# The opening of a group-normalised column-attention kernel: first pair's z, q and k by column on three engines, second pair's projections ahead of the first transposed scores, dummy matmuls in gaps

## Chip, cores and metric

One Trainium2 chip with two dies of four cores each. The program runs on all 8 cores at once; each has its own 32 of the 256 columns of x and reads all of x for the group statistics. The metric is the device time of the slowest core in microseconds (us).

## What is computed

`x` is 1 x 256 x 256 x 256 in fp32 (rows s, columns i, channels c). The output is `x` plus an attention over the rows of each column, with 8 heads of 32 channels, on a group-normalised `x`:

```python
def _gn(v, G=32, eps=1e-5):                      # over all rows and columns, 32 groups of 8 channels
    g = v.reshape(B_, H_, W_, G, C_ // G)
    m, s = mean(g, axis=(1, 2, 4)), var(g, axis=(1, 2, 4))
    return ((g - m) / sqrt(s + eps)).reshape(v.shape)

m_norm = (m - mu) * rsqrt(var + EPS) * ln_w + ln_b          # per row and column, over the channels
q, k, v = heads(m_norm @ wq.T), heads(m_norm @ wk.T), heads(m_norm @ wv.T)
gate = sigmoid(heads(m_norm @ wg.T + bg))                   # q, k, v, gate times the mask
logits = einsum('bihqd,bihkd->bihqk', q, k) / sqrt(d)       # masked
o = einsum('bihqk,bihkd->bihqd', softmax(logits), v) * gate
out = x + transpose(o @ wo.T + bo)
```

## The kernel before, in words

The five engines each run one instruction list, written out by hand and tied to the others by semaphores; what an engine does next is the order of that list. `build_msa` (from line 62) holds all of it: SyncE's queue from 290, POOL from 425, ScalarE from 590, VectorE from 746, PE from 991.

**Statistics.** 64 tiles of 1 MB (`xs`, 12 buffers, line 308) bring all of x. VectorE takes `bn_stats` of each (759), POOL makes deviation and square (473, 475), PE sums them over the tiles (`sum_moments`, 1019 to 1027). The weights are loaded, transposed, folded with `ln_w` and split into a high and a low part in between. Then VectorE reduces the moments (771), POOL takes the power -1/2 (491), and PE broadcasts scale and shift to all partitions (1050, 1053); ScalarE copies the scale out of PSUM (685), VectorE the shift (780).

**Pairs.** A core has 32 columns of i, in 16 pairs. For a pair, `xt` (rows x 2 columns x 256 channels, 512 KB) is loaded (`load_x`, 302) and scaled and shifted into `xn`. VectorE takes row statistics (`row_statistics`, `row_aggregate`); POOL turns the variance into a root and the mean into its negative (`make_rstd`, 513 to 516, three operations); then `z = (xn - mean) * rstd`. For pairs 0 and 1 the scaling and z are VectorE's (`normalise_x`, `normalise_rows`), from pair 2 on POOL's (`scale_x`, `shift_x`, `make_z`).

**Jobs.** `run_job` (1067) is a piece of PE work that fills one PSUM bank, with its drain on other engines: `zt` transposes z; `q`, `k`, `g`, `v`, `out` multiply by a weight in three passes of high and low parts (`PASSES`). Job number 0 or 1 is one half of the output channels (both columns of the pair), for `v` and `out` a column. ScalarE drains the high part (`drain_hi`, 597 and 599) or the gate (605), VectorE the low part or v (`drain`, 846, 850, 855). `held` in `run_job` makes a job wait until the bank's last user is drained; `BANK` and `FIRST_BANK` say which bank.

**Stacks.** q and k are needed with their heads in rows of 97 or 99 partitions. `stack_group` (287) copies one of four head groups with three DMAs of 128 KB; for pair 0 SyncE issues groups 0 and 1 of q and 0 to 2 of k, POOL the rest; from pair 1 on SyncE issues all 24. q's stacks wait until both q jobs are drained, k's until both k jobs are.

**Scores.** For each of 32 sets (a set is a column) there are four units of two heads' scores. `run_sm` (1126) makes scores whose maximum VectorE takes (`maxes`, 821); after four units `split_shift` (828 to 837) and a DMA (`send_shift`, 625) put the maxima into `qs`. `run_st` (1149) makes transposed scores with the shift in them, ScalarE takes the exponential (617), `run_weighted` and `run_sums` multiply with v and sum (POOL adds halves first, 552). In the body for a pair the transposed scores of its even set interleave with the scores of its odd set, and so on, with the jobs of later pairs between the units.

**The opening** runs from the reduction of the moments to the first body. On PE: `keep_warm(36)`, both transposes of pair 0, `keep_warm(6)`, q, k, v, g of pair 0 (two jobs each), first and second scores of set 0, the transposes of pair 1, third and fourth scores, q of pair 1; then the first body, which has k, v and g of pair 1. `keep_warm(n)` (1059) is n matmuls of 128x256 whose result nobody reads. On SyncE's queue: the rows of ones and of the mask, the load of pair 1's x, stacks of q and of k of pair 0, the load of pair 2's x.

## Time and profile before

| | |
|---|---|
| three runs | 765.81, 768.26 and 760.47 us; median 765.81 |
| profiled execution | span 762.0 us on its slowest core (core 3); the eight spans 739.1 to 762.0 |
| own time of the profiled execution | not listed apart from the three; their median stands 3.8 us above its span |
| busy share of the span | PE 80%, weight loads 68%, VectorE 73%, POOL 57%, ScalarE 32% |

The span is the time from the first to the last instruction of a core in one profiled execution; the time of a run is that of the slowest core with what lies around the span. A share of busy time is a mean over the statistics stage (28% of the span), the opening (7%) and the body, which have different limits.

### The profile page before, as it was taken

To read this page: it belongs to the slowest core of one execution; us is meant where nothing else is said; L and a number is where in the kernel's file an instruction comes from. 1 tells how busy PE (TensorE), PEld (TensorE's weight loads), DVE (VectorE), ACT (ScalarE), POOL (GpSimd) and SP (SyncE) were. 2 spreads that over 40 slices of the span, in tenths; PEclk is the share of its full clock that TensorE was granted. 3 is DMA by queue.
4 is the path that set the end of the run, shared out by engine and by line. 5 is a ranking of instruction groups with operands and counts; after the bars stand their busy time and mean duration, and the time that the engine had idled before them with its cause. 6 is when DMAs were issued, how large, how long until landed. Compare 5 with 4: busy or idle time off the path is not lost.

```text
span 762.0 us, 16236 instructions; the slowest of 8 cores (739.1 to 762.0 us)
## 1 busy us (share of the span) xinstructions
PE 605.9 (80%) x5026; PEld 517.7 (68%) x5026; DVE 557.8 (73%) x1130; ACT 244.3 (32%) x315; POOL 433.1 (57%) x437
## 2 busy tenths in 40 slices
PE   0084666444467699999999999999999998999985
PEld 0083555434456587888878878888788777888754
DVE  4777777768766466776877878888679777887764
ACT  0000121000002143444444544454344544544432
POOL 2031222211111446778778878898688787985573
PEclk9999999999997678888899999999999999999999
DMA  8999999999911764858568677587496775955822
GB/s 258 319 332 335 333 327 335 344 333 343 333 55 51 172 149 108 189 122 219 129 162 220 147 208 196 146 234 176 120 227 156 186 186 144 243 147 144 229 76 73
DMA packets 66074, 156.35 MB, mean 205 GB/s; under 512 B 10940, under 2 KB 17372, under 8 KB 57788
## 3 DMA queue, kind: packets, MB, share of 16 engines
q1 hardware_dynamic: 60072, 151.57, 70.1%
q10 hardware_dynamic: 5488, 2.56, 1.2%
q0 software_dynamic: 432, 1.18, 0.7%
q8 instruction: 44, 0.72, 0.4%
q14 instruction: 38, 0.31, 0.1%
HBM read 93.95 MB, written 10.47 MB: 137 GB/s over the span
## 4 chain that ended last, share of the span: by engine, by line
PE 46%; SPq 19%; DMA 17%; DVE 6%; POOL 4%; issue 4%; ACT 3%; ACTq 0%; DVEq 0%; POOLq 0%
PE psum L1089 14%; DMA xs<-x_groups 12%; SPq L308 11%; PE psum L1126 7%; PE psum L1149 7%; PE psum L1110 5%; PE psum L1100 5%; SPq L287 4%; PE psum L1164 3%; POOL key_sums L552 3%; DMA ks<-stage_k 3%; PE psum L1180 2%; ACT probs L617 2%; PE psum L1081 2%; SPq L295 2%
## 5 line engine op out<-in xcount | busy, mean ns | idle before, releaser
L821 DVE TENSOR_REDUCE psum<-psum 128x2 f32<-128x512 f32 x256 | 164.8, 689 | 65.3 <-PE psum L1126 63.4
L759 DVE BATCH_NORM_STATS2 gn_stats<-xs 128x6 f32<-128x512 f32 x256 | 158.2, 681 | 60.6 <-DMA xs<-x_groups 60.0
L552 POOL TENSOR_TENSOR key_sums<-probs 128x1024 f32<-128x1024 f32 x62 | 148.1, 2388 | 60.6 <-ACT probs L617 60.6
L617 ACT ACTIVATE probs<-psum 128x1024 f32<-128x1024 f32 x128 | 131.3, 1027 | 115.7 <-PE psum L1149 115.6
L1025 PE MATMUL psum<-tile_dev,mean_weight 128*128 128x8 f32 x128 | 36.4, 358 | 105.2 <-POOL tile_square L475 105.2
L1025 PEld LDWEIGHTS psum<-tile_dev,mean_weight 128*128 128x128 f32 x128 | 32.8, 317 | 109.6 <-issue 109.6
L1126 PE MATMUL psum<-ks,qs 97*128 97x256 f32 x512 | 89.6, 297 | 14.0 <-DMA ks<-stage_k 11.3
L1126 PEld LDWEIGHTS psum<-ks,qs 97*128 97x128 f32 x512 | 78.2, 200 | 24.2 <-issue 19.0
L1149 PE MATMUL psum<-qs,ks 99*128 99x256 f32 x512 | 85.6, 291 | 4.5 <-DMA qs<-shift 2.6
L473 POOL TENSOR_SCALAR tile_dev<-gn_stats,gn_pilot 128x8 f32<-128x8 f32 x64 | 19.8, 309 | 112.4 <-DVE gn_stats L759 105.6
L1149 PEld LDWEIGHTS psum<-qs,ks 99*128 99x128 f32 x512 | 72.7, 198 | 6.9 <-issue 6.3
L1164 PE MATMUL psum<-probs,v 128*32 128x256 f32 x1024 | 70.4, 394 | 0.0
L544 POOL TENSOR_TENSOR og_lo<-og,og_hi 128x512 fp32r<-128x512 f32 x31 | 39.8, 1285 | 22.5 <-ACT og_hi L633 22.5
L1164 PEld LDWEIGHTS psum<-probs,v 128*32 128x32 f32 x1024 | 30.5, 112 | 19.9 <-issue 7.7
L540 POOL TENSOR_TENSOR og<-og_raw,rsum_all 128x512 f32<-128x512 f32 x31 | 39.9, 1286 | 6.8 <-DMA rsum_all<-rsum_rows 6.8
L1180 PE MATMUL psum<-key_sums,pick 128*32 128x128 f32 x992 | 40.5, 282 | 3.4 <-POOL key_sums L552 3.0
L501 POOL TENSOR_TENSOR xn<-xt,gn_scale_row 128x1024 f32<-128x1024 f32 x14 | 33.4, 2385 | 15.6 <-PE psum L1081 15.6
L599 ACT ACTIVATE stage_k<-psum,bias_k 128x512 fp32r<-128x512 f32 x32 | 22.1, 689 | 59.7 <-PE psum L1089 59.7
L1110 PE MATMUL psum<-w_hi_o,og_hi 128*128 128x256 f32 x128 | 37.8, 295 | 3.6 <-DVE og_lo L987 1.8
L1180 PEld LDWEIGHTS psum<-key_sums,pick 128*32 128x32 f32 x992 | 27.9, 112 | 18.2 <-issue 10.3
L864 DVE SCALAR_TENSOR_TENSOR xb<-psum,keep,xb 128x256 f32<-128x256 f32 x64 | 27.9, 477 | 16.7 <-PE psum L1110 16.7
L597 ACT ACTIVATE zt_hi<-psum 128x512 fp32r<-128x512 f32 x32 | 19.1, 597 | 63.4 <-PE psum L1081 63.4
(143 smaller groups left out, 1380.3 us busy)
## 6 DMA issues: line engine op xcount, KB each, us to landing
xs<-x_groups SPq DMA_DIRECT2D x64, 1024.0 KB, 27.3
ks<-stage_k SPq DMA_DIRECT2D x189, 128.0 KB, 3.5
qs<-stage_q SPq DMA_DIRECT2D x186, 128.0 KB, 2.4
xt<-x_own SPq DMA_DIRECT2D x16, 512.0 KB, 5.8
xb<-x_own SPq DMA_DIRECT2D x16, 512.0 KB, 4.1
rsum_all<-rsum_rows SPq DMA_DIRECT2D x31, 256.0 KB, 3.5
out<-xb SPq DMA_DIRECT2D x15, 512.0 KB, 4.2
rsum_rows<-rsum ACTq DMA_DIRECT2D x31, 64.0 KB, 2.5
```

The costliest lines, as they stand in the source:

```text
L308: sp.dma_start(xs[:, j % STAT_BUFFERS, :], x_groups[j]).then_inc(s_stat_x[j % STAT_BUFFERS], 16)
L552: nc.gpsimd.tensor_tensor(key_sums[:, m, :, :], probs[:, m, 0, :, :], probs[:, m, 1, :, :], ALU.add)\
L617: nc.scalar.activation(probs[:, unit // 2, unit % 2, :, :].rearrange("p g q -> p (g q)"), scores.rearrange("p b n -> p (b n)"), ACT.Exp).t ...
L759: last = nc.vector.bn_stats(gn_stats[:, j, n, :], xs[:, j % STAT_BUFFERS, n * STAT_CHUNK:(n + 1) * STAT_CHUNK])
L821: nc.vector.tensor_reduce(neg_max[:, :, unit + 4 * h], sm_psum[:, h, :].rearrange("p (q k) -> p q k", q=NQ), X, ALU.max, negate=True).then ...
L1025: nc.tensor.matmul(psum[:, 6, 64:64 + STAT_VALUES], mean_weight[:, :], tile_dev[:, b], start=first, stop=last_tile)
L1089: last = nc.tensor.matmul(ps, w[:, c, number * P:(number + 1) * P], zt[b][:, c, :], start=(n == 0), stop=(n == 5))
L1110: last = nc.tensor.matmul(ps[:, q * C:(q + 1) * C], ogt[number][a][:, m, q * P:(q + 1) * P], w[:, m, :], start=(n == 0), stop=(n == 5))
L1126: last = nc.tensor.matmul(sm_psum[:, h, q * S:(q + 1) * S], qs[par][0:ROWS_MAX, head, col * S + q * P:col * S + (q + 1) * P], ks[par][0:RO ...
L1149: last = nc.tensor.matmul(scores[:, g // 2, (g % 2) * S:(g % 2 + 1) * S], ks[par][0:ROWS_ALL, 4 * m + g, col * S + k * P:col * S + (k + 1) ...
L1164: last = nc.tensor.matmul(o_psum[32 * g:32 * g + 32, m * S:(m + 1) * S], vt[par][:, col, k, h:h + HEAD_DIM], probs[:, m, k, g, :], start=( ...
L1180: last = nc.tensor.matmul(sum_psum[32 * g:32 * g + 32, :], pick[:, 2 * m + q, :], key_sums[:, m, g, q * P:(q + 1) * P], start=(m == 0 and ...
```

## The change

**First pair by column.** For pair 0 a job `zt`, `q` or `k` of number 0 or 1 is now a column with all channels, and no longer a half of the channels with both columns (`by_column`). VectorE scales and shifts column 0, POOL column 1; ScalarE copies the shift out of PSUM as well as the scale. VectorE takes statistics, variance plus epsilon and z of each column, POOL only the power. The `q` and `k` jobs of a column need only that column's transposes; so does `v`.

**Second pair.** Its x goes to a buffer of its own (`xt_second`, over spent weight buffers), loaded behind statistics tile 50, and is normalised there by POOL (`normalise_second`, `make_rstd(1)`, `make_z(1)`). The load of pair 2 takes the place that pair 1's had, and waits for the scaling of pair 0 alone. On PE its transposes come ahead of the first scores; v and g stand between the scores of set 0; q and k follow the fourth scores. The first body no longer has jobs of pair 1. ScalarE sends the first shift ahead of the drains of pair 1's q and k.

**Banks, rstd.** Pair 0 and 1 have banks of their own in the table; a seventh job bank is the one that the dummies and the weighted sums write. For all pairs `make_rstd` is one operation of POOL instead of three: VectorE adds epsilon, z subtracts the mean.

**Dummies.** `keep_warm(5)` behind the sums of tiles 57 to 62 (six times); 28 instead of 36 behind the broadcasts; 10 instead of 6 ahead of the first q.

```diff
+FIRST_BANK = {("q", 0, 0): 2, ("k", 0, 0): 3, ("q", 1, 0): 4, ("k", 1, 0): 5, ("v", 0, 0): 6, ("v", 1, 0): 0,
...
+def by_column(kind, pair):
+    return pair == 0 and kind in ("zt", "q", "k")
...
             def load_x(pair):
-                if pair >= 1:
-
-                    sp.wait_ge(s_affine, 2 * pair - 1)
+                if pair == 2:
+
+                    sp.wait_ge(s_first_scaled[0], 1)
+                    sp.wait_ge(s_first_scaled[1], 1)
+                elif pair >= 3:
+
+                    sp.wait_ge(s_affine, 2 * pair - 3)
...
+                elif j == 50:
+
+                    sp.wait_ge(s_w_transposed, 4)
+                    sp.dma_start(xt_second[:, :, :, :], x_cols[:, :, 2:4, :]).then_inc(s_x_second, 16)
...
-            load_x(1)
+            load_x(2)
...
+            nc.gpsimd.tensor_tensor(second_column, xt[:, :, 1, :], gn_scale_row[:, :].unsqueeze(1).to_broadcast([P, NQ, C]),
+                                    ALU.mult).then_inc(s_first_scaled[1], 1)
...
+            for i in range(2):
+                pool.wait_ge(s_first_var[i], 1)
...
-                nc.gpsimd.tensor_scalar(row_rstd[:, :], row_mv[:, :, 1], LN_EPS, None, ALU.add).then_inc(s_row_rstd, 1)
-                nc.gpsimd.tensor_scalar(row_minus[:, :], row_mv[:, :, 0], -1.0, None, ALU.mult).then_inc(s_row_rstd, 1)
-                pool.wait_ge(s_row_rstd, 3 * pair + 2)
...
-            make_rstd(0)
+            normalise_second()
+            make_rstd(1)
+            make_z(1)
             pool.wait_ge(s_ones_set, 64)
             pool.wait_ge(s_drained["q"], 2)
             stack_group(pool, "q", 0, 2, s_stack_pool[2])
-            make_rstd(1)
...
+            drain_hi("g", 0, 1, 1)
+            drain_hi("g", 1, 1, 1)
             for g in range(4):
                 wait_stacked(act, 0, g, 0)
             send_shift(0, 0, 0)
+            drain_hi("q", 0, 1, 1)
+            drain_hi("q", 1, 1, 1)
+            drain_hi("k", 0, 1, 1)
+            drain_hi("k", 1, 1, 1)
...
+                if j == STAT_TILES - 7:
+                    pe.wait_ge(s_w_hi, 5)
+                    pe.wait_ge(s_w_lo, 5)
+                if STAT_TILES - 7 <= j < STAT_TILES - 1:
+                    keep_warm(5)
...
+                        pe.wait_ge(s_drained["zt"], number + 1)
+                        for m in range(NM):
+                            n = 0
+                            for c in range(NC):
+                                for a, b in PASSES:
+                                    w = (w_hi, w_lo)[a][kind]
+                                    last = nc.tensor.matmul(ps[:, m * S:(m + 1) * S], w[:, c, m * P:(m + 1) * P],
+                                                            zt[b][:, c, number * S:(number + 1) * S],
...
-            keep_warm(36)
+            keep_warm(28)
             run_job("zt", 0, 0, 0, 0)
+            keep_warm(10)
+            run_job("q", 0, 0, 0, 0)
             run_job("zt", 1, 0, 0, 0)
-            keep_warm(6)
-            run_job("q", 0, 0, 0, 0)
+            run_job("k", 0, 0, 0, 0)
+            run_job("v", 0, 0, 0, 0)
             run_job("q", 1, 0, 0, 0)
-            run_job("k", 0, 0, 0, 0)
             run_job("k", 1, 0, 0, 0)
-            run_job("v", 0, 0, 0, 0)
             run_job("v", 1, 0, 0, 0)
             run_job("g", 0, 0, 0, 0)
             run_job("g", 1, 0, 0, 0)
-            run_sm(0, 0, 0, 0, 0)
-            run_sm(0, 0, 0, 0, 1)
             run_job("zt", 0, 0, 1, 0)
             run_job("zt", 1, 0, 1, 0)
+            run_sm(0, 0, 0, 0, 0)
+            run_job("v", 0, 0, 1, 0)
+            run_sm(0, 0, 0, 0, 1)
+            run_job("v", 1, 0, 1, 0)
             run_sm(0, 0, 0, 0, 2)
+            run_job("g", 0, 0, 1, 0)
             run_sm(0, 0, 0, 0, 3)
+            run_job("g", 1, 0, 1, 0)
             run_job("q", 0, 0, 1, 0)
             run_job("q", 1, 0, 1, 0)
+            run_job("k", 0, 0, 1, 0)
+            run_job("k", 1, 0, 1, 0)
...
-                if left >= 1:
+                if left >= 1 and not first:
                     run_job("v", 0, pair, 1, par)
```

How the instructions stand on VectorE, from the shift of the group normalisation on, before (`stage_q_57` is the high part of q, `_58` the low part):

```order
L780 COPY gn_shift_row<-psum 128x256
L789 TENSOR_TENSOR xn<-xt,gn_scale_row 128x1024
L792 TENSOR_TENSOR xn<-xn,gn_shift_row 128x1024
L806 BN_STATS row_stats<-xn 128x6 x4
L812 MEMSET wait_carrier 128x1
L814 BN_AGGR row_mv<-row_stats 128x2 x4
L799 TENSOR_SCALAR xn<-xn,row_minus,row_rstd 128x256 x4
L846 TENSOR_TENSOR zt_lo<-psum,zt_hi 128x512 x2
L789 TENSOR_TENSOR xn<-xt,gn_scale_row 128x1024
L792 TENSOR_TENSOR xn<-xn,gn_shift_row 128x1024
L850 SCALAR_TENSOR_TENSOR stage_q_58<-psum,bias_q,stage_q_57 128x512 x2
L806 BN_STATS row_stats<-xn 128x6 x4
```

The same stretch now (`_59` and `_60` are the high and low part of q, `_61` and `_62` of k; `xn_second` is pair 1):

```order
L853 TENSOR_TENSOR xn<-xt,gn_scale_row 128x2x256
L857 TENSOR_TENSOR xn<-xn,gn_shift_row 128x2x256
L864 BN_STATS row_stats<-xn 128x6 x2
L868 BN_AGGR row_mv<-row_stats 128x2 x2
L873 TENSOR_SCALAR row_rstd<-row_mv 128x2
L864 BN_STATS row_stats<-xn 128x6 x2
L868 BN_AGGR row_mv<-row_stats 128x2 x2
L873 TENSOR_SCALAR row_rstd<-row_mv 128x2
L880 TENSOR_SCALAR xn<-xn,row_mv,row_rstd 128x256 x4
L933 TENSOR_TENSOR zt_lo<-psum,zt_hi 128x2x256
L937 SCALAR_TENSOR_TENSOR stage_q_60<-psum,bias_q,stage_q_59 128x256 x2
L933 TENSOR_TENSOR zt_lo<-psum,zt_hi 128x2x256
```

The copy of the shift and the two passes over 1024 columns are gone; passes over half as much, statistics in two parts, and z stand there, and q of column 0 is drained ahead of the transposes of column 1. What follows now is k and v of column 0, pair 1's row statistics, and only then q of column 1.

PE around the first scores (`ks_46`, `qs_44` are the stacks of the even pairs), before, from the last matmul of g of pair 0 to the second pair's first q:

```order
L1089 MATMUL psum<-zt_hi,w_lo_g 128x512
L1126 MATMUL psum<-ks_46,qs_44 128x256 x8
L1081 MATMUL psum<-ident,xn 128x128 x8
L1126 MATMUL psum<-ks_46,qs_44 128x256 x8
L1089 MATMUL psum<-zt_hi,w_hi_q 128x512
```

The same place now, from the last matmul of g of pair 0 to v of pair 1:

```order
L1207 MATMUL psum<-zt_hi,w_lo_g 128x512
L1199 MATMUL psum<-ident,xn_second 128x128 x8
L1244 MATMUL psum<-ks_46,qs_44 128x256 x4
L1218 MATMUL psum<-w_hi_v,zt_hi 128x256
L1218 MATMUL psum<-w_lo_v,zt_hi 128x256
L1218 MATMUL psum<-w_hi_v,zt_lo 128x256
```

The transposes of pair 1 moved from behind the second scores to ahead of the first, and v of pair 1 came from the first body to stand behind them.

SyncE's queue at the end of the statistics, before:

```order
L325 DMA bo_row<-bo 128x256
L308 DMA xs<-x_groups 128x2048 x2
L302 DMA xt<-x_own 128x2x512
L308 DMA xs<-x_groups 128x2048 x19
L365 DMA mask_rows<-mask_t 32x256
L371 DMA qs_44<-ones_rows 3x4096
```

The same place now:

```order
L349 DMA bo_row<-bo 128x256
L332 DMA xs<-x_groups 128x2048 x2
L326 DMA xt<-x_own 128x2x512
L332 DMA xs<-x_groups 128x2048 x6
L355 DMA xt_second<-x_own 128x2x512
L332 DMA xs<-x_groups 128x2048 x13
L393 DMA mask_rows<-mask_t 32x256
L399 DMA qs_44<-ones_rows 3x4096
```

A load of 512 KB, pair 1's x, now stands between the tiles, with 13 of them behind it.

## Rows read from the trace of the kernel before

**Rows 1.** Spans and mean granted clock of two cores
```profile
core 1: 755.2 us, clock 0.979
...
core 3: 762.0 us, clock 0.948
```
**Rows 2.** Windows: span, busy PE, PEld, DVE, ACT, POOL, then clock, DMA share, GB/s
```profile
180.00:190.00 10.00, 4.26 (x18) 4.07 (x18) 8.15 (x14) 0.00 (x0) 1.74 (x7) 1.00 0.99 344
```
**Rows 3.** Timeline of DVE: start, us, line, operation [idle before <- releaser]
```profile
209.20 10.06 DVE L759 BATCH_NORM_STATS2 gn_stats<-xs 128x6 f32<-128x512 f32 x16 [0.68 <-DMA xs<-x_groups]
...
221.83 0.17 DVE L771 TENSOR_REDUCE gn_moments<-psum 128x2 f32<-128x16 f32 x1 [2.49 <-PE psum L1027]
...
226.55 1.22 DVE L789 TENSOR_TENSOR xn<-xt,gn_scale_row 128x1024 f32<-128x1024 f32 x1 [0.31 <-DVE gn_shift_row L780]
...
229.21 1.40 DVE L806 BATCH_NORM_STATS2 row_stats<-xn 128x6 f32<-128x256 f32 x4
...
233.15 1.38 DVE L799 TENSOR_SCALAR xn<-xn,row_minus,row_rstd 128x256 f32<-128x256 f32 x4 [2.02 <-POOL row_rstd L516]
...
243.53 0.75 DVE L850 SCALAR_TENSOR_TENSOR stage_q<-psum,bias_q,stage_q 128x512 fp32r<-128x512 f32 x1 [0.83 <-ACT stage_q L599]
```
**Rows 4.** Timeline of POOL: the power, and a pass of 128x512
```profile
232.00 1.05 POOL L516 TENSOR_TENSOR row_rstd<-row_rstd,minus_half 128x4 f32<-128x4 f32 x1
...
304.32 1.29 POOL L540 TENSOR_TENSOR og<-og_raw,rsum_all 128x512 f32<-128x512 f32 x1
```
**Rows 5.** Timeline of PE: first broadcast, dummies, first q matmul
```profile
223.66 1.19 PE L1050 MATMUL psum<-indicator,gn_rstd 128*128 128x256 f32 x2 [1.95 <-POOL gn_rstd L491]
...
236.27 1.63 PE L1062 MATMUL psum<-w_hi_q 128*128 128x256 f32 x6
...
238.26 0.76 PE L1089 MATMUL psum<-zt_hi,w_hi_q 128*128 128x512 f32 x1 [0.36 <-DVE zt_lo L846]
```
**Rows 6.** Timeline of SyncE's queue: issues of the stacks
```profile
244.36 4.42 SPq L287 DMA_DIRECT2D qs<-stage_q  x6
...
248.87 7.12 SPq L287 DMA_DIRECT2D ks<-stage_k  x9
...
271.47 7.71 SPq L287 DMA_DIRECT2D qs<-stage_q  x12
```
**Rows 7.** Timeline of PE: scores L1126, transposed scores L1149
```profile
255.80 1.19 PE L1126 MATMUL psum<-ks,qs 97*128 97x256 f32 x4 [3.66 <-DMA ks<-stage_k]
...
263.60 1.36 PE L1126 MATMUL psum<-ks,qs 97*128 97x256 f32 x4 [0.54 <-DVE psum L821]
...
273.46 0.70 PE L1149 MATMUL psum<-qs,ks 99*128 99x256 f32 x4
...
289.50 0.80 PE L1126 MATMUL psum<-ks,qs 97*128 97x256 f32 x4
```
**Rows 8.** Windows as in rows 2: core 3 twice, then core 0
```profile
256.00:260.00 4.00, 1.68 (x7) 1.42 (x8) 1.30 (x2) 0.00 (x0) 0.00 (x0) 0.50 1.06 218
...
305.00:338.00 33.00, 33.00 (x289) 28.12 (x288) 24.24 (x53) 14.67 (x19) 25.57 (x19) 0.81 0.62 151
...
305.00:338.00 33.00, 32.77 (x310) 27.76 (x309) 27.69 (x60) 16.61 (x22) 29.18 (x22) 1.00 0.73 177
```
**Rows 9.** Chain that ended last, a DMA; page's part 6, landing
```profile
252.14 6.93 DMA ks<-stage_k
...
ks<-stage_k SPq DMA_DIRECT2D x189, 128.0 KB, 3.5
```
**Rows 10.** Timeline of DVE, line 828: core 0 twice, core 3 twice
```profile
324.27 0.17 DVE L828 CAST max_parts<-psum 128x16 fp32r<-128x16 f32 x1
...
353.19 0.17 DVE L828 CAST max_parts<-psum 128x16 fp32r<-128x16 f32 x1
...
331.75 0.17 DVE L828 CAST max_parts<-psum 128x16 fp32r<-128x16 f32 x1
...
364.44 0.17 DVE L828 CAST max_parts<-psum 128x16 fp32r<-128x16 f32 x1
```

235 lines of the change are left out of this document (154 added, 81 removed).

## The prediction

> **What bounds the kernel now.** I read the spans of the cores first: the slowest ran 762.0 us, core 1 of the same die 755.2 [rows 1]. All later times are of the slowest core, in us from its start, where no other core is named. Then the busy time by stage. Up to about 209 the core streams 64 statistics tiles at 344 GB/s with its DMA engines 0.99 busy, while PE is under half busy [rows 2]: memory bounds that stage. From the second pair on PE is busy 33.00 of 33 us [rows 8], so PE bounds the body. Between the two lies the opening, where no engine is full: VectorE reduces the moments at 221.83 and the first scores wait until 255.80 [rows 3, 7]. The timelines show one thing after the other: scale, shift, row statistics, a power on POOL, z, transposes, q, and then SyncE's queue, which issues 6 DMAs of q in 4.42 us and 9 of k in 7.12, the k ones when the q ones are out [rows 3 to 6]. PE idles 3.66 us ahead of the first scores, and its clock is at 0.50 then [rows 7, 8].
>
> **The load that moves.** The second pair's x (512 KB) was loaded after the statistics; now it stands behind tile 50, inside the stage that memory bounds. 0.524 MB at 344 GB/s [rows 2] is +1.5 us. Nothing covers it. The 10.06 us in which VectorE works off the last four tiles without a wait [rows 3] would, if they stayed where they are; but they start when the first of the four has landed, and the same stream brings it. Ends: 0 and 1.6; I take 1.5. The third pair's load takes the old place and is early: free.
>
> **The dummy matmuls in the statistics.** Five after each of six tiles, about 1.1 us at the cold rate of 213 ns (six took 1.63 us with their tail [rows 5]), beside waits of PE that leave it more than half idle [rows 2]. They can bring a clock that is up for the last sums of moments and the two broadcasts of scale and shift (1.19 us for the first [rows 5]): half of these, some 1.0 us of it on the path. Ends: 0 (the records grant 1.00 in that stage already [rows 2]) and 1.7. I take 1.0; it is inside the next sum.
>
> **z, q and k by column.** Before, from the start of the scaling at 226.55 to z at 234.53: two passes of 1.22, statistics of 1.40, aggregation, three POOL operations with the power of 1.05 last, and z of 1.38 [rows 3, 4]. Now VectorE takes column 0 in passes of about 0.65, and POOL column 1 in two of 1.29, its price for 128x512 [rows 4]. VectorE no longer waits for its own copy of the shift either, so with the 1.0 of the dummies it starts at 224.3. POOL's column is ready at 227.0, and so is VectorE's variance of column 0; the statistics of column 1 end at 228.3; the power (two values; I take 0.8, at most the 1.05 of four) runs beside them. z of column 0 is ready at 229.1, of column 1 at 229.9: 5.4 and 4.6 us earlier. Transposes and their two copies put the first q job at 231.3, against 238.26 [rows 5]. A job costs the same as before (12 x 256 columns for 6 x 512: 6 x 512 / 0.81 / 2.4 GHz = 1.6 us, 1.3 at 1.00). But the second half of q now stands behind k and v of column 0 on PE (three jobs), and behind the second pair's row statistics (1.4 and an aggregation) on VectorE: q is out of PSUM at 239.9, against 244.28 [rows 3]. Gain at q: 4.4. Ends: 2.4 (no gain from the dummies, and without the 1.0 us that six cold matmuls cost the old q job) and 5.4.
>
> **SyncE's queue.** Its first six DMAs still wait for both halves of q and its nine of k follow; 4.42 and 7.12 stay [rows 6]. So the first scores come 4.4 earlier, at 251.4 before the load's 1.5. POOL's six stacks follow its new work for pair 1 (two passes, a power, z) and still end before SyncE's: free.
>
> **The second pair's jobs.** Its v and g (four jobs) leave the first body and stand among the first scores, its k two places earlier. From the first to the fourth scores it was 7.80 us [rows 7]. Now three jobs and three scores stand there, at a clock that starts at 0.50: 1.1 + 2.6 + 1.1 + 2.0 + 0.5 + 1.3 = 8.6, so +0.8. Ends: -1.7 (clock up at once; then the landings of k bound, about 6.1) and +3.1 (cold throughout, 3 x 3.6). From the fourth scores to the first transposed scores it was 9.86 [rows 7]; now five jobs and two scores of 0.55: 9.1, so -0.8. Ends: -1.4, and +1.0 if the drains of q, now behind the shift rows on ScalarE, come late.
>
> **The first body.** From there to the third set's first scores it was 16.04 us [rows 7], and four jobs (6.4 us) are gone from it. PE alone would need 9.6. But something else is late next: the stacks of pair 1. SyncE needs 7.71 for 12 DMAs of q, 0.5 for a load, 2.4 for the first three of k [rows 6], and a landing of 3.5 [rows 9]. It starts when q of pair 1 is drained, 2.0 us ahead of the first transposed scores before and some 0.4 ahead now. That makes 13.7, so -2.3 and not -6.4. With a landing of 6.93, as on the chain [rows 9], it is 17.1 and the term is +1.1. I take -1.4, nearer to the median landing. The exponentials and maxima (about 2 us a unit) and POOL's key sums end at some 12.5, hidden below that.
>
> **The rest.** POOL loses two small operations a pair and VectorE gains one; neither bounds the body [rows 8]: 0.
>
> **The sum** against the profiled execution: +1.5 - 4.4 + 0.8 - 0.8 - 1.4 = -4.3, a span of 757.7 for 762.0. The times shown have a median of 765.81, 3.8 above the span; that is carried over: 765.8 - 4.3 = 761.5.
>
> **A rule weighed.** In 305 to 338 core 3 was granted 0.81 and core 0, of the same die, 1.00 [rows 8]. A pair took core 3 32.69 us and core 0 28.92 [rows 10]: that level costs 3.8 us a pair, about what the whole change wins. The Trainium skill, "TensorE: Matmul & The Clock Gate", Part 1, says that a die is held to 13/16 of its clock once three of its cores run dense matmuls. By that rule dummies on every core are the wrong thing to add; it would also put core 0 at 0.81, and the row does not agree. By the rule all pairs would take 32.7 us in both kernels and the sum would stand as it is; by the rows the level comes to some cores for some time. I leave it as it was.
>
> **The rivals.**
> Slower: the dummies bring the 0.81 level to the slowest core for longer. Place: from the end of the statistics on; price: 3.8 us a pair [rows 10]; from two more pairs on it eats the gain, and with three the time is 765.8 - 4.3 + 11.4 = 773. For: core 3 has that level in the body, on top of a late start. Against: core 0 ran the same 42 dummies and was at 1.00.
> Little: the queue takes what the opening wins. Stacks of pair 1 land late (+1.1 in place of -1.4) and the scores run cold (+3.1 in place of +0.8): 765.8 + 0.5 = 766, and 764 if one of the two holds. For: a landing of 6.93 us on the chain [rows 9]. Against: the median landing is half of it.
> Much: the terms fall at their good ends, or the lighter POOL shows in the body: some 5 us more, 756.5. For: POOL is busy 29.18 of 33 us on core 0 [rows 8]. Against: PE is busy 32.77 there.
> Not as it says: the clock does not rise before the broadcasts and only the split by column works: 762.5, within the forecast.
>
> **How the numbers follow.** Forecast (a gain of 2 to 7) 0.50, little 0.22, much 0.18, slower 0.10. A measurement of this kernel tells about 1%, here 7.7 us, from no change. Faster by more needs 758.1: most of "much" and an edge of the forecast, 0.21. Slower by more needs 773.5: half of "slower" and the tail of "little", 0.07. Within 1%: 0.72. The terms' ends add to -9.3 and +4.8 about the old time; with the clock's level behind it I take 755.0 to 769.5 and leave out the tail of the slow rival.
>
> **What would show it.** In the new profile: VectorE reduces the moments about 1 us later than 221.83 (1.5 less what the clock gives); z of column 0 is ready about 8 us behind that; q is out of PSUM 18 to 19 us behind it (22.4 before [rows 3]); the first scores stand 30 behind it (34.0 before); fourth scores to first transposed scores take near 9; and PE waits for the stacks of k ahead of the third set's scores. Wrong would be: statistics that end no later; scores that wait for v or g; PE waiting for the shift rows; or pairs of the body that take another time at the same clock.

## The result, and the profile after

The changed kernel takes 772.93 us (median of four runs, 771.44 to 777.14) beside 766.38 for the kernel before: ratio 1.016, 95% interval 1.0105 to 1.0215. A second group of runs gave 773.68 and 1.0149 (1.0106 to 1.0192). A run in which the cores of one die show a lower granted clock than the others and take longer is slow, and the ratios use the fast runs alone, which is why 1.016 is not the quotient of the two medians (1.009). The forecast was 761.5, with 755.0 to 769.5 as its range: the change makes the kernel slower, by 1 to 2%, and the forecast said faster.

The spans first, and each core's mean granted clock (core 7 is the slowest). No core has the low mean clock that core 3 had before [rows 1].

```profile
core 0: 758.6 us, clock 0.984
core 1: 767.8 us, clock 0.973
...
core 7: 769.9 us, clock 0.973
```

VectorE in the opening, core 7. The reduction of the moments stands 2.60 us behind the last statistics, as before. Column 0's z ends 9.5 us behind the reduction. Column 1's z, the same two instructions of 128x256, takes 4.87 us where column 0's took 0.73, and the first `zt_lo`, for which q waits, can only follow at 237.81:

```profile
223.22 0.17 DVE L835 TENSOR_REDUCE gn_moments<-psum 128x2 f32<-128x16 f32 x1 [2.49 <-PE psum L1124]
...
226.84 0.69 DVE L853 TENSOR_TENSOR xn<-xt,gn_scale_row 128x512 f32<-128x512 f32 x1 [1.66 <-ACT gn_scale_row L746]
227.76 1.45 DVE L857 TENSOR_TENSOR xn<-xn,gn_shift_row 128x512 f32<-128x512 f32 x1 [0.23 <-ACT gn_shift_row L749]
...
231.95 0.73 DVE L880 TENSOR_SCALAR xn<-xn,row_mv,row_rstd 128x256 f32<-128x256 f32 x2
233.02 4.87 DVE L880 TENSOR_SCALAR xn<-xn,row_mv,row_rstd 128x256 f32<-128x256 f32 x2 [0.33 <-POOL row_rstd L533]
237.81 0.68 DVE L933 TENSOR_TENSOR zt_lo<-psum,zt_hi 128x512 fp32r<-128x512 f32 x1
```

POOL on the same core. Its two passes for the second pair (L556, L559) cover just that time; its z of the second pair (L573) takes 4.86 us, and only then come its stacks:

```profile
226.88 1.79 POOL L524 TENSOR_TENSOR xn<-xt,gn_scale_row 128x512 f32<-128x512 f32 x1 [1.96 <-ACT gn_scale_row L746]
228.81 1.54 POOL L528 TENSOR_TENSOR xn<-xn,gn_shift_row 128x512 f32<-128x512 f32 x1
...
232.89 2.37 POOL L556 TENSOR_TENSOR xn_second<-xt_second,gn_scale_row 128x1024 f32<-128x1024 f32 x1
235.40 2.34 POOL L559 TENSOR_TENSOR xn_second<-xn_second,gn_shift_row 128x1024 f32<-128x1024 f32 x1
...
250.59 4.86 POOL L573 TENSOR_SCALAR xn_second<-xn_second,row_mv,row_rstd 128x256 f32<-128x256 f32 x4 [0.18 <-POOL row_rstd L565]
255.39 3.42 POOL L307 DMA_DIRECT2D qs<-stage_q  x6
```

SyncE's queue on that core. q's transfers start 26.9 us behind the reduction, where before it was 22.5 [rows 3, 6]:

```profile
250.13 3.93 SPq L307 DMA_DIRECT2D qs<-stage_q  x6
254.16 8.87 SPq L307 DMA_DIRECT2D ks<-stage_k  x9
```

PE on that core: the first q job, the second pair's transposes, the first scores, which stand 35.1 us behind the reduction (34.0 [rows 3, 7]):

```profile
238.64 0.55 PE L1189 MATMUL psum<-zt_hi,w_hi_q 128*128 128x256 f32 x1 [4.00 <-DVE zt_lo L933]
...
255.59 1.07 PE L1199 MATMUL psum<-ident,xn_second 128*128 128x128 f32 x8 [2.66 <-POOL xn_second L573]
258.33 1.19 PE L1244 MATMUL psum<-ks,qs 97*128 97x256 f32 x4 [1.67 <-DMA ks<-stage_k]
```

In the body a pair can no longer be done in 28.9 us at the granted clock of 1.00: the shortest of its middle periods is about 30.1. POOL's z in the groups by line, the kernel before (calls | busy us, mean ns of one | idle us before them):

```profile
L523 POOL TENSOR_SCALAR xn<-xn,row_minus,row_rstd 128x256 f32<-128x256 f32 x56 | 30.4, 554 | 2.5 <-POOL row_rstd L516 2.5
```

and the changed kernel:

```profile
L573 POOL TENSOR_SCALAR xn<-xn,row_mv,row_rstd 128x256 f32<-128x256 f32 x56 | 67.8, 1223 | 2.5 <-POOL row_rstd L565 2.5
```

The table sets the stretches of the traces beside each other, read off VectorE's timeline. "Statistics end" is the start of the memset of `max_parts`, "opening" the time from there to the first `split_shift`, and P1, P2 and so on, the periods, are the times from each second split to the next; "P3 to 14" is the mean of the twelve middle periods. The numbers are means of the eight cores, in us. "Mean core" is the mean of the eight spans over the runs of a kernel that its ratio uses, less the same for the kernel before in its group of runs; it is steadier than the slowest core alone.

| kernel | ratio of the slowest core (95%) | mean core | statistics end | opening | P1 | P2 | P3 to 14 |
|---|---|---|---|---|---|---|---|
| before | 1 | 0 | 218.7 | 45.9 | 31.8 | 30.6 | 29.92 |
| before again (`g13_before`) | | | 221.1 | 45.7 | 31.1 | 29.7 | 29.82 |
| changed | 1.016 (1.0105, 1.0215) | | 219.5 | 49.5 | 31.8 | 32.0 | 30.30 |
| changed again (`g14_after`) | 1.0149 (1.0106, 1.0192) | +13.5 | 224.2 | 49.9 | 31.8 | 31.4 | 30.37 |
| `e1_z_add` | 1.0149 (1.0095, 1.0203) | +10.9 | 219.0 | 50.7 | 31.4 | 32.5 | 29.93 |
| `e2_before_sub` | 1.0155 (1.0108, 1.0203) | +14.6 | 219.0 | 46.0 | 31.6 | 31.0 | 30.96 |
| `e3_z_sub_own` | 1.0198 (1.0144, 1.0252) | +15.6 | 219.1 | 49.9 | 31.9 | 31.8 | 30.53 |
| `e4_z_add_mv` | 1.0160 (1.0115, 1.0206) | +11.7 | 220.0 | 51.1 | 31.6 | 31.1 | 29.94 |
| `e5_pool_after_z` | 1.0025 (0.9982, 1.0068) | +6.1 | 220.3 | 44.1 | 31.6 | 31.9 | 30.38 |
| `e6_no_stat_dummies` | 1.0117 (1.0013, 1.0220) | +11.6 | 220.4 | 49.8 | 32.3 | 30.7 | 30.26 |
| `e7_q_first` | 1.0162 (1.0084, 1.0240) | +15.2 | 220.2 | 52.7 | 32.5 | 31.8 | 30.56 |
| `e8_vg_body` | 1.0139 (1.0053, 1.0225) | +13.9 | 219.9 | 49.4 | 33.6 | 31.8 | 30.33 |
| `f9_z_and_wait` | 1.0109 (1.0071, 1.0147) | +6.4 | 223.8 | 45.0 | 31.9 | 31.0 | 30.15 |
| `e10_filler` | 1.0153 (1.0096, 1.0209) | +10.3 | 223.6 | 49.1 | 31.7 | 31.7 | 30.01 |
| `f11_stack_first` | 1.0064 (1.0028, 1.0099) | +4.7 | 222.7 | 43.7 | 31.9 | 32.4 | 30.07 |
| `f12_dummies` | 1.0032 (1.0002, 1.0062) | +2.6 | 224.1 | 42.9 | 32.2 | 30.7 | 29.83 |
| `g15_late_load` | 0.9997 (0.9971, 1.0023) | +0.5 | 223.6 | 42.8 | 32.3 | 30.5 | 30.04 |
| `g16_no_stat_dummies` | 1.0041 (1.0006, 1.0076) | +2.8 | 222.2 | 42.8 | 31.8 | 32.1 | 30.13 |
| `h17_load_behind` | 0.9995 (0.9970, 1.0020) | -0.2 | 222.3 | 42.7 | 31.8 | 30.7 | 29.88 |
| `h18_load_behind_plain` | 1.0078 (1.0050, 1.0107) | +2.2 | 222.8 | 42.8 | 32.2 | 32.3 | 30.18 |

So the loss is found in stretches. From the first two traces the mean span grows by 10.5 us (751.6 to 762.1): statistics +0.8, opening +3.6, P2 +1.4, twelve middle periods of +0.38 each 4.6. From the two traces taken beside each other it grows by 16.4 (751.4 to 767.8): +3.1, +4.2, P1 +0.7, P2 +1.7, and 12 x 0.55 = 6.6. The first pair of traces makes P1 and P2 look too good: in that trace of the kernel before, cores 2 and 3 ran P1 to P4 at a granted clock near 0.81, 32.2 to 33.1 us each. Its other six cores have 31.3 and 29.9 as means of P1 and P2, close to the 31.1 and 29.7 of `g13_before`.

The second table is the opening in steps, means of the eight cores, in us behind the reduction of the moments; the last two columns are the times from the first scores to the fourth and from there to the first transposed scores.

| kernel | first transposes | first q job | SyncE's q | first scores | to fourth | to transposed |
|---|---|---|---|---|---|---|
| before | 12.86 | 16.16 | 21.83 | 32.89 | 8.03 | 9.16 |
| changed | 9.61 | 15.41 | 26.38 | 34.99 | 10.03 | 9.55 |
| `e5_pool_after_z` | 9.62 | 11.88 | 20.87 | 29.43 | 10.09 | 9.58 |
| `e7_q_first` | 9.61 | 15.41 | 25.31 | 39.27 | 8.93 | 9.61 |
| `e1_z_add` | 9.61 | 15.41 | 26.24 | 38.02 | 8.18 | 9.55 |
| `e10_filler` | 9.61 | 15.41 | 26.08 | 34.17 | 10.45 | 9.55 |
| `f9_z_and_wait` | 9.61 | 11.87 | 20.86 | 32.62 | 7.87 | 9.54 |
| `f11_stack_first` | 9.61 | 11.87 | 20.10 | 29.53 | 9.70 | 9.55 |
| `f12_dummies` | 9.61 | 11.88 | 20.08 | 31.59 | 6.79 | 9.54 |

### The profile page after: what moved, and what is told of

It reads as the page before. It is cut to its first block, busy times and chain, and to the rows that moved or that the text cites. A ratio compares the mean times of both kernels' runs of the same rounds, so it can differ in the third digit from the quotient of the medians.

```text
span 769.9 us, 16339 instructions; the slowest of 8 cores (756.9 to 769.9 us)
## 1 busy us (share of the span) xinstructions
PE 608.7 (79%) x5076; PEld 517.0 (67%) x5076; DVE 562.0 (73%) x1143; ACT 244.7 (32%) x320; POOL 474.5 (62%) x414
## 4 chain that ended last, share of the span: by engine, by line
SPq 31%; PE 27%; POOL 11%; DMA 10%; issue 10%; DVE 6%; ACT 4%; ACTq 0%; DVEq 0%; POOLq 0%
SPq L332 18%; PE psum L1207 7%; SPq L307 7%; PE psum L1267 5%; PE psum L1244 5%; DMA xs<-x_groups 4%; DMA ks<-stage_k 4%; PE psum L1228 4%; POOL key_sums L602 3%; POOL xn L573 3%; ACT probs L678 2%; POOL og_lo L594 2%; PE psum L1218 2%; DMA qs<-shift 2%; SPq L315 2%
## 5 line engine op out<-in xcount | busy, mean ns | idle before, releaser
L573 POOL TENSOR_SCALAR xn<-xn,row_mv,row_rstd 128x256 f32<-128x256 f32 x56 | 67.8, 1223 | 2.5 <-POOL row_rstd L565 2.5
L1282 PE MATMUL psum<-probs,v 128*32 128x256 f32 x1024 | 68.7, 384 | 0.0
L1282 PEld LDWEIGHTS psum<-probs,v 128*32 128x32 f32 x1024 | 30.9, 110 | 18.5 <-issue 8.0
L581 POOL TENSOR_TENSOR xb<-xb,bo_row 128x1024 f32<-128x1024 f32 x16 | 38.2, 2388 | 0.0
```

The costliest lines, as they stand in the source:

```text
L573: last = nc.gpsimd.tensor_scalar(rows[:, r, :], rows[:, r, :], row_mv[:, r, 0:1], row_rstd[:, r:r + 1], ALU.subtract, ALU.mult)
L1282: last = nc.tensor.matmul(o_psum[32 * g:32 * g + 32, m * S:(m + 1) * S], vt[par][:, col, k, h:h + HEAD_DIM], probs[:, m, k, g, :], start=( ...
```

## The experiments

**POOL's z: what makes it dear, and what it costs.** Theory A: the new form of the instruction lengthens the body. Rival B: it lies beside other work. First `e1_z_add`, the changed kernel with the old form:

```diff
+                nc.gpsimd.tensor_scalar(row_minus[:, :], row_mv[:, :, 0], -1.0, None, ALU.mult).then_inc(s_row_rstd, 1)
...
-                    last = nc.gpsimd.tensor_scalar(rows[:, r, :], rows[:, r, :], row_mv[:, r, 0:1], row_rstd[:, r:r + 1],
-                                                   ALU.subtract, ALU.mult)
+                    last = nc.gpsimd.tensor_scalar(rows[:, r, :], rows[:, r, :], row_minus[:, r:r + 1], row_rstd[:, r:r + 1],
+                                                   ALU.add, ALU.mult)
```

> Edit: the changed kernel, but GpSimd's make_z takes a tile row_minus of its own (mean times -1, made by one small GpSimd operation ahead of the power) and the pair of operations ADD, MULT, as the kernel before did; everything else stays. Theory A (GpSimd's make_z in the form SUBTRACT, MULT on row_mv costs 1223 ns an instruction against 554, 2.7 us a pair, and this lengthens the body from 28.9 to 30.1 us a pair): make_z falls to about 0.55 us an instruction, the period of a pair at full clock to 28.9 to 29.2 us, and the time by some 13 to 18 us from 772.9, to about 757 (0.985 to 0.992 of the kernel before). Rival B (the body is longer because the opening hands the queues and banks over in another phase, or because og_lo and the key sums stand otherwise on GpSimd; the cost of make_z lies beside other work): make_z falls as well, but the period stays at 30.1 us and the time between 769 and 773. The opening itself is touched only where the second pair's z stands ahead of the stacks: some 2.6 us less of GpSimd, of which at most 1.7 us can show, since the first scores wait for a stack there.

`e2_before_sub` is the reverse, in the kernel before:

```diff
-                    last = nc.gpsimd.tensor_scalar(xn[:, r, :], xn[:, r, :], row_minus[:, r:r + 1], row_rstd[:, r:r + 1],
-                                                   ALU.add, ALU.mult)
+                    last = nc.gpsimd.tensor_scalar(xn[:, r, :], xn[:, r, :], row_mv[:, r, 0:1], row_rstd[:, r:r + 1],
+                                                   ALU.subtract, ALU.mult)
```

> Edit: the kernel before, with nothing changed but GpSimd's make_z, which subtracts row_mv[:, r, 0:1] (SUBTRACT, MULT) instead of adding row_minus; the small operation that makes row_minus stays, since VectorE's normalise_rows still reads it. Theory A: the period of a pair goes from 28.9 to about 30.1 us, and the time from 766.4 up by 14 to 18 us, to about 782 (1.018 to 1.024). Rival B: within 0.3% of the kernel before, since the operation lies beside other work.

`e3_z_sub_own` has `ALU.subtract` with a tile of its own, `e4_z_add_mv` `ALU.add` with `row_mv`; the latter leaves out the negation, so it adds the mean that z should lose, with the same work:

> Edit: as e1_z_add, but the tile of its own holds the mean itself and make_z subtracts it (SUBTRACT, MULT); so the operation of the changed kernel with the operand's layout of the kernel before. If the operation SUBTRACT is what makes the instruction dear: about 1.22 us an instruction and a time near the changed kernel's 772.9. If it is the operand (a scalar read out of every second place of row_mv, next to the variance): 0.55 us and a time near e1_z_add's.

> Edit: the changed kernel with ADD for SUBTRACT in GpSimd's make_z and the operand row_mv as it is; it computes (x + mean) times rstd for the pairs from the second on, so that part of the computation is changed and the amount of work is not. If the operation is dear: 0.55 us an instruction, and a time near e1_z_add's (some 757). If the operand is: 1.22 us and 772.9. If only the two together are, both this one and e3_z_sub_own read 0.55 us.

POOL's z in the groups by line of `e3_z_sub_own`:

```profile
L575 POOL TENSOR_SCALAR xn<-xn,row_minus,row_rstd 128x256 f32<-128x256 f32 x56 | 67.9, 1223 | 2.5 <-POOL row_rstd L567 2.5
```

and of `e4_z_add_mv`:

```profile
L573 POOL TENSOR_SCALAR xn<-xn,row_mv,row_rstd 128x256 f32<-128x256 f32 x56 | 30.3, 555 | 2.5 <-POOL row_rstd L565 2.5
```

In `e1_z_add` the mean is 554 ns, in `e2_before_sub` 1227. It is the operation: 554 and 555 ns with ADD, 1223 to 1227 with SUBTRACT, whatever the operand. And it costs time. In the kernel before, this edit alone makes the ratio 1.0155; its middle periods are 30.9 to 31.2 on every core, where they were 28.9 at the least and 29.92 as a mean. The periods have a floor that POOL sets: 28.9 with ADD, and with SUBTRACT 30.9 with both small operations of `make_rstd`, 30.3 with one (`e3_z_sub_own`), 30.1 with none (changed). The window of 30 us from 380, core 0 at full clock, in the kernel before (columns as in rows 2):

```profile
380.00:410.00 30.00, 29.49 (x290) 24.78 (x289) 24.53 (x55) 14.47 (x18) 26.04 (x19) 1.00 0.73 184
```

in the changed kernel:

```profile
380.00:410.00 30.00, 29.18 (x286) 24.38 (x284) 24.22 (x54) 14.48 (x18) 27.34 (x17) 1.00 0.73 193
```

and in `e2_before_sub`:

```profile
380.00:410.00 30.00, 28.61 (x279) 23.56 (x279) 23.50 (x53) 13.89 (x17) 27.00 (x19) 1.00 0.67 166
```

What PE waited for in the last, 350 to 470 (line waited at, releaser: us, times, longest us):

```profile
PE psum L1180 <- POOL key_sums L552: 3.4, 8, 0.7
PE psum L1110 <- POOL og_lo L544: 1.0, 3, 0.3
```

POOL's busy time rises from 26.04 to 27.34 and 27.00 us of 30, PE's falls from 29.49 to 29.18 and 28.61, and PE waits for `key_sums` and `og_lo`, which stand behind z on POOL. The size was expected too large in `e1_z_add`: the middle periods did come back to 29.93, worth 4.4 us over twelve of them, but not to 28.9, and the slowest core's time only fell to 768.08, not 757. That is a miss of theory A's number, with two reasons. In the kernel before the floor of 28.9 is often not reached either, so the 1.2 between the floors 28.9 and 30.1 is worth 0.4 to 0.6 a pair (the 2.0 between 28.9 and 30.9 is worth 1.0). And the opening got longer, 50.7 us for 49.5. `e4_z_add_mv` did the same, 51.1. The ratio of `e2_before_sub`, too, is below the 1.018 to 1.024 that was expected.

**A faster instruction, a longer opening.** In `e1_z_add` the first scores stand 38.0 us behind the reduction, 3.0 later than in the changed kernel, though nothing became slower. PE waits there for the first stack of k. What changed is that POOL's nine stacks are issued 2.6 us sooner (31.65 us behind the reduction before, 29.07 now, means of the cores), beside SyncE's. `e10_filler` gives the 2.4 us back as idle work:

```diff
             make_z(1)
+            twice = gn_scale_row[:, :].unsqueeze(1).to_broadcast([P, 4, C])
+            nc.gpsimd.tensor_tensor(key_sums[:, :, :, :].rearrange("p m g s -> p (m g s)")[:, 0:4 * C].rearrange("p (a c) -> p a c", a=4), twice, twice, ALU.add).then_inc(s_filler, 1)
+            pool.wait_ge(s_filler, 1)
```

> Edit: e1_z_add plus one idle GpSimd operation of 128x1024 (about 2.4 us, a sum into key_sums that nothing reads) behind make_z of the second pair, so that GpSimd's nine stack transfers are issued as late as in the changed kernel, while z is as cheap as in e1_z_add. Theory G (the cheap z brought GpSimd's stack transfers forward beside SyncE's k stacks, the DMA engines are full there, and the first k stack lands later; that is why e1_z_add's opening is 50.7 us and e4_z_add_mv's 51.1, though GpSimd has 2.7 us less to do, against 49.5 and 49.9 with the dear z): the wait of the first scores for the k stack falls from 8.0 us (core 0 of e1_z_add) to 5 to 6 us, and the opening is 49.4 to 50.2 us. Rival: the opening is bound by GpSimd's own transfers as the last to land, so it gets up to 2.4 us longer, 52 to 53 us. Body as in e1_z_add, 29.9 us a pair.

PE's waits for stacks of k in 245 to 268, core 1 of `e1_z_add`:

```profile
PE psum L1246 <- DMA ks<-stage_k: 7.9, 1, 7.9
```

and of `e10_filler`:

```profile
PE psum L1250 <- DMA ks<-stage_k: 4.7, 2, 3.9
```

Theory G holds: over the eight cores the longest wait falls from 7.0 to 8.1 us to 3.9 to 4.1, the first scores come 3.9 us earlier and the opening is 49.1 for 50.7. Idle work on POOL shortened it. The DMA engines are the likely reason: they are full while the stacks are moved, so what POOL adds beside SyncE's first stack of k is time for that stack. Windows of `e1_z_add`, core 0 (the last two columns are the DMA share and GB/s):

```profile
250.00:254.00 4.00, 1.36 (x10) 0.86 (x8) 1.29 (x2) 1.77 (x3) 4.00 (x8) 1.00 0.97 237
254.00:258.00 4.00, 0.00 (x0) 0.00 (x0) 0.00 (x0) 0.00 (x0) 3.84 (x5) 0.68 1.04 231
258.00:262.00 4.00, 2.49 (x12) 2.52 (x13) 1.30 (x2) 0.00 (x0) 2.10 (x1) 0.50 1.07 235
```

**VectorE beside POOL.** `e5_pool_after_z`:

```diff
                 rows = [P, NQ * 2, C]
+                pool.wait_ge(s_first_z, 2)
                 pool.wait_ge(s_x_second, 16)
```

> Edit: the changed kernel, with one wait more: GpSimd's normalise_second waits until VectorE has both columns' z (s_first_z at 2), so its two passes of 2.37 and 2.34 us no longer run beside VectorE's z of column 1. Theory C (these two passes hold VectorE's two small instructions of L880, which take 4.87 us beside them and 0.73 us for column 0, and with them the first zt_lo and the first q job): z of column 1 takes 0.73 us, and the first q job starts 3 to 4 us earlier behind the reduction of the moments (15.4 us now). Whether the opening (from the memset of max_parts to the first split of the maxima, 49.5 us as a mean of the cores, 45.9 in the kernel before) gets as much shorter depends on the next theory: if the second column of q stands behind k, v and the second pair's statistics, 2 to 4 us. Rival: 4.87 us is a slip of the records, or the q job waits for something else; the start does not move. The body keeps its period of 30.1 us, so the time falls by at most 4 us, to about 769 to 771 where the changed kernel has 772.9.

VectorE's z of columns 0 and 1 and the next drain, core 0:

```profile
232.87 0.74 DVE L881 TENSOR_SCALAR xn<-xn,row_mv,row_rstd 128x256 f32<-128x256 f32 x2
233.94 0.73 DVE L881 TENSOR_SCALAR xn<-xn,row_mv,row_rstd 128x256 f32<-128x256 f32 x2 [0.33 <-POOL row_rstd L533]
235.17 0.69 DVE L934 TENSOR_TENSOR zt_lo<-psum,zt_hi 128x512 fp32r<-128x512 f32 x1 [0.50 <-ACT zt_hi L652]
```

Column 1's z takes 0.73. The first q job starts 11.88 us behind the reduction instead of 15.41, the q stacks 5.5 earlier, the opening is 44.1 us for 49.5, and the ratio falls to 1.0025. The gain is larger than was expected: PE's clock is at 1.00 through the jobs here, while in the changed kernel it is 1.00 ahead of the wait of 4 us and 0.50 behind it. Two windows of the changed kernel, core 7:

```profile
238.00:242.00 4.00, 3.36 (x16) 3.39 (x17) 0.49 (x1) 0.37 (x1) 0.00 (x0) 0.50 0.00 0
242.00:246.00 4.00, 4.00 (x28) 4.00 (x27) 1.81 (x4) 1.91 (x5) 0.00 (x0) 0.74 0.02 4
```

and of `e5_pool_after_z`, core 0:

```profile
234.00:238.00 4.00, 3.55 (x31) 3.38 (x30) 1.36 (x3) 0.88 (x2) 2.98 (x2) 1.00 0.12 45
238.00:242.00 4.00, 4.00 (x37) 4.00 (x36) 2.96 (x7) 1.88 (x5) 1.79 (x1) 1.00 0.00 0
```

How VectorE was held shows in the view of that one line in the changed kernel, core 7 (durations least, median and most, then the starts of the first and the last of the four):

```profile
L880 DVE TENSOR_SCALAR xn<-xn,row_mv,row_rstd x4: 405/1402/2559, 232.0 to 235.3; 128x256 f32<-128x256 f32 x4
```

The last of the four starts at 235.3, when POOL's first pass ends (232.89 + 2.37), and lasts 2559 ns, to the end of its second (235.40 + 2.34 = 237.74). The first of column 1's two starts at 233.02, within POOL's first pass, and ends at 235.4, just behind it. So it is an exclusion for the length of a whole instruction. The Trainium skill, "SBUF — State Buffer", section "Who interferes with whom", says that a VectorE instruction in a two-port mode (`tensor_scalar` can enter one) and a GpSimd instruction shut each other out, whoever is first, for the whole instruction; the trace agrees with the exclusion. Who was first cannot be read from the starts: the last of the four started at 235.33, POOL's second pass at 235.40, and yet the pass took no longer than in `e5_pool_after_z` (2.34 us for 2.40). The same section of the Trainium skill says that a VectorE instruction with two SBUF inputs also contends with a GpSimd one that reads SBUF; that agrees too: the shift of column 0 took 1.45 us beside POOL's passes, and the scaling of the same size, which began just ahead of POOL's, 0.69.

**The dummies in the statistics.** `e6_no_stat_dummies` drops the `keep_warm(5)` behind six tiles.

> Edit: the changed kernel without the five dummies after each of the last six but one statistics tiles; keep_warm(28) and keep_warm(10) stay. Theory D (the dummies bring nothing: the sums beside them take 0.56 and 0.57 us as before, the reduction of the moments stands 2.60 us behind the memset with them and 2.61 without): the statistics end within their own scatter (215.6 to 222.0 us by core), the opening and the time are within 0.3% of the changed kernel. Rival: they keep the clock up, and without them the indicator products and the first jobs run slower, by up to 1 us.

The opening is 49.8 for 49.5, the statistics end 0.9 later, the ratio 1.0117 has an interval from 1.0013 to 1.022. The reduction stands 2.60 or 2.61 us behind the memset in all the kernels, with the dummies and without. The first transposes follow the reduction by 9.61 us in both as well. So the dummies bring nothing in the opening.

**The order of the jobs.** `e7_q_first`:

```diff
             run_job("zt", 1, 0, 0, 0)
-            run_job("k", 0, 0, 0, 0)
-            run_job("v", 0, 0, 0, 0)
             run_job("q", 1, 0, 0, 0)
+            run_job("k", 0, 0, 0, 0)
             run_job("k", 1, 0, 0, 0)
+            run_job("v", 0, 0, 0, 0)
```

> Edit: the changed kernel, with the first pair's jobs on TensorE in the order zt0, q0, zt1, q1, k0, k1, v0, v1 (now zt0, q0, zt1, k0, v0, q1, k1, v1), ScalarE's drains likewise, and on VectorE the drains of q1, k0 and k1 ahead of the second pair's row statistics. Theory E (the transfers of q start only when both columns are drained, and the second column stands behind k0, v0 and 2.2 us of statistics): q is drained some 3 to 4 us earlier (22.5 us behind the reduction of the moments instead of 26), SyncE's queue starts by as much earlier, and the opening gets 2 to 4 us shorter; k is drained no later. Rival: the opening is bound by the sixteen stacks and their bytes, and the start of the q stacks only shifts a wait: under 1 us.

A miss: the opening got 3.2 us longer. PE's longest waits on core 2, 230 to 275:

```profile
PE psum L1189 <- DVE zt_lo L933: 5.8, 2, 4.0
PE psum L1199 <- POOL xn_second L573: 5.5, 1, 5.5
```

SyncE's queue opens only 1.1 us sooner: k0 and v0 had filled PE's wait for `zt` of column 1, and with q1 next that wait is idle at the clock's low level. And the second pair's statistics, now behind the drains of k, make POOL's z late, for whose transposes PE waits 5.5 us ahead of the first scores. In the changed order those transposes come first, so POOL's z of the second pair is on the path of the first pair.

`e8_vg_body` puts `run_job("v", 0, 0, 1, 0)` and the three others back into the first body, with their drains.

> Edit: the changed kernel, with the second pair's v and g jobs (four jobs on TensorE, with their drains) taken out of the gaps between the first scores and put back in the first body, where the kernel before has them; their two banks go back to 1 and 0. Theory F (they fill gaps that are waits for the k stacks, so they cost nothing ahead of the first transposed scores and spare the first body some 5 us of TensorE): the opening stays within 0.5 us and the first period (31.8 us) gets 1 to 3 us longer. Rival (the jobs run at the clock's lower level, 0.50, between the scores and delay the later sets and the shift): the opening gets 1.5 to 2.5 us shorter, and the first period longer by no more than that; the time is then the same.

Theory F holds: opening 49.4 for 49.5, P1 33.6 for 31.8. The moved v and g are the part of the change that is free in the opening and saves 1.8 us in the body.

**Putting it together.** `f9_z_and_wait` has the edits of `e1_z_add` and `e5_pool_after_z`.

> Edit: the edits of e1_z_add and e5_pool_after_z together in the changed kernel (GpSimd's make_z adds a negated mean; normalise_second waits until VectorE has both columns' z). If the two causes are separate, they add: an opening of 44 to 46 us (44.1 with the wait alone, 49.5 in the changed kernel; cheaper z alone made it 50.7), a mean of the twelve middle periods of 29.9 us (30.3 now), and a time 9 to 13 us under the changed kernel's 772.9, that is 757 to 762 in a session where the kernel before has about 760: ratio 0.990 to 1.003. If one of them hides behind the other, the ratio stays above 1.005.

The opening (45.0) is what was expected, the middle periods (30.15) fell half as far, and the ratio, 1.0109, did not come down below that of the wait alone. In the opening the two work against each other. With the cheap z POOL's stacks are issued 23.7 us behind the reduction instead of 26.1, PE's longest wait for a stack of k is 7.0 to 7.9 us on the eight cores instead of 1.6 to 2.3, and the first scores come 3.2 us later than in `e5_pool_after_z`: theory G once more. In the body, the ten traces of changed kernels with the ADD form of z have 29.83 to 30.18 us for P3 to 14, so the 30.15 is within what one trace differs from another.

`f11_stack_first` moves `stack_group(pool, "q", 0, 2, ...)` ahead of `make_rstd(1)` and VectorE's drain of q1 ahead of `row_statistics(1)`. `f12_dummies` adds in front of the first scores

```diff
+            pe.wait_ge(s_drained["k"], 2)
+            for _ in range(30):
+                nc.tensor.matmul(sm_psum[:, 1, 0:HD], w_hi["q"][:, 0, 0:P], w_hi["q"][:, 0, :], start=True, stop=True)
```

> Edit: f9_z_and_wait, and on GpSimd the stack transfers of q's group 2 stand ahead of make_rstd(1) and make_z(1), and on VectorE q1's drain ahead of the second pair's row statistics. Theory H (the span from the drained q to the first split is 24 stacks of 128 KB at the DMA engines' full rate, 21 us in both kernels; the transfers should start together as in the kernel before): q drained 0.8 us earlier, the last stack lands 1 to 2 us earlier, opening 42 to 44 us, time 1 to 3 us under f9_z_and_wait. Rival (theory G's effect is the stronger: more transfers beside the first k stack only delay the first scores, and the second pair's z comes 2 us later): opening the same as in f9_z_and_wait or up to 1.5 us longer.

> Edit: f11_stack_first plus 30 dummy matmuls into a bank of the scores, between the second pair's transposes and the first scores, where TensorE waits for the k stack and its granted clock falls to 0.50. Theory K (the first scores and the second pair's v jobs run at 0.50 only because TensorE idled before them): granted clock 1.00 in the 8 us behind the first scores, first to fourth scores 1 to 3 us shorter, opening as much shorter. Rival: the scores are paced by the arrival of the k stacks, not by the clock; the opening moves by under 0.5 us and the dummies are free or cost up to 1 us where they end after the stack has landed.

`f11_stack_first`: opening 43.7 for 45.0, as theory H has it. In `f12_dummies` the scores start at 254.75 on core 1, in `f11_stack_first` at 252.53 on core 4. A window behind that start, `f11_stack_first`, core 4:

```profile
256.00:260.00 4.00, 3.45 (x17) 3.20 (x16) 1.99 (x3) 0.00 (x0) 1.32 (x1) 0.50 0.51 111
```

and `f12_dummies`, core 1:

```profile
256.00:260.00 4.00, 3.97 (x30) 3.62 (x30) 3.68 (x7) 0.00 (x0) 0.79 (x1) 1.00 0.35 77
```

The clock is 1.00 instead of 0.50 and the time from the first to the fourth scores is 6.79 us instead of 9.70, but the 30 dummies (5.32 us) end behind the landing of the stack, so the scores start 2.06 later; together the fourth come 0.85 earlier and the opening is 0.8 shorter. The clock did what theory K says, but of the 2.9 us only 0.8 reach the opening, less than the theory had and more than its rival.

**The statistics.** With an opening 3 us shorter than before, the time was still 1.003. Both kernels once more, beside each other, and two places for the load of the second pair's x:

```diff
-                elif j == 50:
-
-                    sp.wait_ge(s_w_transposed, 4)
-                    sp.dma_start(xt_second[:, :, :, :], x_cols[:, :, 2:4, :]).then_inc(s_x_second, 16)
...
             sp.wait_ge(s_stat_used, STAT_TILES)
+            sp.wait_ge(s_w_transposed, 4)
+            sp.dma_start(xt_second[:, :, :, :], x_cols[:, :, 2:4, :]).then_inc(s_x_second, 16)
```

(this is `h17_load_behind`; in `g15_late_load` the two lines stand behind the store of `mask_rows`; `g16_no_stat_dummies` and `h18_load_behind_plain` are the same two without the dummies in the statistics).

> The kernel before, unchanged, once more with a trace of its own beside the other three, as the reference for their stretches. In the group of f9_z_and_wait the statistics of four variants of the changed kernel ended at 223.8, 223.6, 222.7 and 224.1 us (mean of the cores), in the earlier groups at 219.0 to 220.4; the kernel before stood at 218.7 in its only trace. If groups of runs differ as a whole, it reads about 222 here (its mean core's span was 753.7 beside f9_z_and_wait and 750.3 beside e1_z_add); if only the changed kernel's statistics vary, it reads 218.7 again.

> The changed kernel, unchanged, beside the others: 1.012 to 1.022 of the kernel before; opening 49.5 us, middle periods 30.3 us. Its statistics end 0 to 1.5 us behind those of the kernel before (the load of the second pair's x, 512 KB, stands among them).

> Edit: f12_dummies, with the load of the second pair's x issued behind the last statistics tile and the store of the mask's rows instead of behind tile 50. Theory L (512 KB among the statistics tiles hold them up by 1.5 us, as the prediction had it): statistics end 1 to 2 us earlier than in g14_after, everything else as in f12_dummies (opening 42.9, middle periods 29.8), so a ratio of 1.000 to 1.003 where f12_dummies had 1.0032. Rival (the loads run ahead of VectorE's statistics and have slack): no difference in the statistics' end, and if the load lands late for normalise_second, an opening up to 1 us longer.

> Edit: g15_late_load without the six times five dummies inside the statistics. Theory D as before (they bring nothing and cost nothing): statistics end, opening and ratio within 0.3% of g15_late_load. Rival: they take clock or TensorE time from the sums of the last tiles; the statistics end 0.5 us or more earlier without them.

> Edit: g15_late_load, with the load of the second pair's x issued only when VectorE has used the last statistics tile (in g15_late_load it was queued behind the last tile's load, so it still shared the DMA engines with the nine tiles in flight). The engines are busy 0.99 to 1.01 at 325 to 340 GB/s through the statistics, so 512 KB are worth 1.6 us there. Theory L: the statistics end 1.5 to 2.5 us earlier than g15_late_load's 223.6, near g13_before's 221.1; the load lands before normalise_second needs it (13 us later), so the opening stays at 42.8 to 43.5; the ratio is 0.994 to 0.999, the first that is under the kernel before. Rival: the statistics' end varies by itself from run to run (g13_before's 221.1 against 218.7), so it does not move, and the ratio stays at 1.000.

> Edit: h17_load_behind without the six times five dummies inside the statistics, so that nothing of the change is left in the statistics phase. Theory D and L together: the same end of the statistics, opening and ratio as h17_load_behind, within 0.3%. Rival: the dummies matter after all (g16_no_stat_dummies ended its statistics 1.4 us earlier than g15_late_load but took 2.3 us longer as a mean of the cores): then the statistics end 1 us earlier than in h17_load_behind, or the time is 2 us longer.

The DMA engines are full there (`g14_after`, core 0; the last two numbers are share and GB/s):

```profile
120.00:140.00 20.00, 10.95 (x48) 10.36 (x48) 14.33 (x24) 2.37 (x6) 4.12 (x13) 1.00 1.00 329
160.00:180.00 20.00, 7.98 (x35) 7.17 (x34) 13.59 (x24) 0.37 (x1) 2.87 (x11) 1.00 1.00 321
```

The statistics of the changed kernel end at 224.2 beside 221.1 of before, with the load queued late at 223.6, wholly behind at 222.3. The 221.1 is itself 2.4 later than the 218.7 of the first trace of the kernel before, so that much of the later end is not the change's. The direction is that of theory L, but its size (0.8 and 3.1 in the two pairs) is not settled. `g15_late_load` ended them 0.6 us earlier than `g14_after` and `h17_load_behind` 1.3 earlier than `g15_late_load`, both less than was expected. The versions with the load moved reach the kernel before: 0.9997 and 0.9995. Both without the statistics dummies are slower, by 0.4% and 0.8%, where 0.3% at most was expected, and not in the statistics but in P2 and the middle periods.

What makes these longer can be read from the traces. Of the 104 periods P2 to P14 of the eight cores, 13 take 32 us or more in `g16_no_stat_dummies` beside 9 in `g15_late_load`, and 15 in `h18_load_behind_plain` beside 4 in `h17_load_behind`. All 20 traces together have 147 such periods among 2080; in 141 of them the granted clock was below 0.9 over some 4 us, and in none of the other 1933. That is no effect of the statistics dummies in every kernel: `e6_no_stat_dummies` has one long period where the changed kernel has 3 and 6. Why they are frequent in some kernels, and whether the dummies have a part in it, stays open.

`h17_load_behind` is the best version that was tried. It is 1.5% faster than the changed kernel (0.9995 beside 1.0149) and the same as the kernel before: 3.0 us won in the opening against `g13_before`'s 45.7, given back in statistics (+1.2), P1 (+0.7) and P2 (+1.0).

## Why the prediction was wrong

**The load that moves, +1.5.** Not contradicted: +0.8 and +3.1 in two pairs of traces, where the kernel before by itself differs by 2.4.

**The dummies, -1.0.** Wrong, they bring 0; the lower end of the term was the true one. The reduction follows the memset by 2.60 us with them and without, and the first transposes the reduction by 9.61.

**z by column.** The start of the scaling behind the reduction did come forward, 3.6 us for 4.7 [rows 3], since VectorE no longer copies the shift. "Now VectorE takes column 0 in passes of about 0.65, and POOL column 1 in two of 1.29": the prices were those of an engine alone. Side by side VectorE's were 0.69 and 1.45, POOL's 1.79 and 1.54. z of column 0 came 9.5 us behind the reduction for 8.

**q, -4.4. The first step that failed.** "POOL's six stacks follow its new work for pair 1 ... and still end before SyncE's: free." The new work was weighed only for what stands behind it on POOL. It was dear for VectorE beside it: two passes held z of column 1 for 4.1 us, and with it q, PE and PE's clock. q's stacks were issued 26.4 us behind the reduction (mean of the cores) for 21.8 before, +4.6 and not -4.4. `e5_pool_after_z` takes this away alone and gives 5.5 us back there and 5.4 in the opening. Even then the gain is 1.0, not 4.4: k0, v0 and the second pair's statistics between the two halves of q cost more than was summed, though the order of `e7_q_first` did not win them. Draining q1 ahead of these statistics on VectorE (`f11_stack_first`) put q's stacks at 20.1, a gain of 1.7.

**SyncE's queue, "4.42 and 7.12 stay".** q's part took 3.93 us on core 7 and k's 8.87, longer than was said. Still the first scores followed q's issue by 8.6 us for 11.1 (means of the cores), with POOL's stacks late: the one place where the late POOL helped.

**The scores, +0.8 and -0.8.** Measured +2.0 (8.03 to 10.03) and +0.4 (9.16 to 9.55), both within the stated ends. From the first to the fourth scores the granted clock was 0.69 as a mean of the cores, and PE also waited 1.29 us for the next stacks of k, for which the sum of 8.6 has no term.

**The first body, -1.4.** From the first transposed scores to the third set's first scores it is 15.13 us for 14.90 (means of the cores; 15.20 for 14.42 in the second pair of traces): +0.2 and +0.8, no gain. Part of that is the base. The 16.04 is core 3's, which ran at a granted clock of 0.81 there; six cores took 14.5 to 14.7. And the bound was another. The sum let the stacks of pair 1 bound this stretch, at 13.7 us. PE did not wait for them on any core, but 1.8 us for VectorE's maxima on every core and twice up to 0.4 for ScalarE's exponentials, work that the sum had ended at 12.5 and hidden. v and g did leave the body, and P1 would be 1.8 us longer with them (`e8_vg_body`).

**The second period.** No term of the sum stands for it, and it grew by 1.4 and 1.7 us. Three cores of the changed kernel's first trace have 33.3, 33.5 and 35.0 us, the others 30.5 to 31.0. On these three PE waited 1.7 to 2.5 us for the shift and for stacks of k, and then its clock fell. Core 1, what PE waited for from 300 to 336 and a window behind it:

```profile
PE psum L1267 <- DMA qs<-shift: 2.5, 1, 2.5
```

```profile
324.00:328.00 4.00, 3.54 (x16) 3.57 (x17) 0.00 (x0) 1.02 (x1) 3.59 (x2) 0.50 0.49 144
```

**The rest, "neither bounds the body" and so 0. The second step that failed.** It counted two small POOL operations fewer and took the four of z at their old price, though the diff changes their operation. They went from 554 to 1223 ns, 2.7 us a pair less 0.5 for the small ones, on an engine that was 29.18 of 33 us busy beside PE [rows 8]. `e2_before_sub` shows it in the kernel before, +14.6 us on the mean core. In the changed kernel the twelve middle periods are 4.6 and 6.6 us of the loss. The rival that let a lighter POOL show in the body had the sensitivity right and the sign of the change wrong.

**The rivals.** "Slower" had 773 right and its cause wrong: the low level of the clock did not come for longer, no core of the changed kernel's profile shows it. "Little" had two of its parts (scores cold, stacks late) and not the larger two.

**The range.** The ends of the terms as they are stated add to -10.8 and +4.4, not to -9.3 and +4.8; the measured time is outside with either.

The mean core's growth closes with the measured stretches (10.5 and 16.4 above). What stays open: the size of the load's term, and why PE waits often for the shift and the stacks in some kernels and so has more of the long periods.

## What to carry to other kernels

Price every instruction whose operator changes as a new one, even where shape and count stay, on the engine that has least slack beside the one that is full. Work given to an idle GpSimd is not free while VectorE runs small instructions on the critical path: look at what VectorE does in just those microseconds. And where the DMA engines are full, look at what is issued beside the transfer that is awaited: here GpSimd's transfers, 2.6 us sooner, made the first scores 3.0 us later.

## What the runs showed of the hardware

- GpSimd's `tensor_scalar` on 128x256 fp32 with per-partition scalars took 554 ns as ADD, MULT and 1223 to 1227 ns as SUBTRACT, MULT, with either operand layout. VectorE's took 0.73 us for two with SUBTRACT, and before 1.38 for four with ADD [rows 3]: hardly a difference there.
- Two GpSimd passes of 2.4 us made two VectorE instructions of 0.36 us end 4.87 us after their start; without them 0.73.
- A wait of some microseconds on PE costs more than itself. `e5_pool_after_z`, core 7, second period (34.9 us, where core 6 has 30.2): PE waited for the shift and for a stack of k (293 to 332):

```profile
PE psum L1268 <- DMA qs<-shift: 1.2, 1, 1.2
PE psum L1245 <- DMA ks<-stage_k: 1.0, 1, 1.0
```

and then ran at 0.58 and 0.57 (windows):

```profile
316.00:320.00 4.00, 2.90 (x44) 1.90 (x40) 1.75 (x3) 0.93 (x3) 1.34 (x2) 1.00 0.99 226
320.00:324.00 4.00, 2.84 (x14) 2.84 (x14) 1.79 (x3) 1.39 (x2) 3.83 (x3) 0.58 0.77 212
324.00:328.00 4.00, 4.00 (x18) 3.72 (x18) 2.07 (x4) 1.02 (x1) 2.14 (x2) 0.57 0.23 68
```

Periods of 32 to 35 us stand among those of 29 to 30 in the kernel before too (`g13_before`, core 5: 32.4 and 33.4), with windows of 4 us at 0.57 in both. Where PE waits next to nothing for transfers there are none: `e2_before_sub`, whose middle periods are at least 30.9, has not one.
